# Local attention and feed-forward of two layers: four blocks with barriers against one block with interleaved turns

## The chip, the cores and the metric

The kernel runs on one core of one Trainium2 chip. The metric is the device time of one execution in microseconds; the median of three runs is 2442.8 us.

## What is computed

The input x has 4 batches of 1024 rows of 128 numbers. Two layers each do `x = x + s * silu(g)`, where s is an attention and g a second branch, both of the layer-normed x. The change touches g of the first layer only, which is itself a small model of two layers:

```python
for l in range(2):
    h = shift_token(x)                  # second half of the columns from the row before
    q, k, v = split(h @ wqkv)           # 8 heads of 64
    q, k = rotary_xpos(l2norm(q) * qs, l2norm(k) * ks)
    x = x + local_attention(q, k, v) @ wo   # each window of 64 rows sees itself and the one before
    h = layernorm(shift_token(x)) @ w1 + b1
    a, g = split(h)                     # 341 each
    x = x + (a * gelu(g)) @ w2 + b2
```

## The kernel before

`build` (L2597) runs seven stages by `phase` (L2606): each has its own block, and at its end come a barrier of all engines, the clearing of its semaphores and a second barrier. The stages are: the first attention with its projections; local attention (L1233) and feed-forward (L1630) of layer 0; the same two of layer 1; the middle stage with the second attention; and the end. Each engine runs its own program, in order; semaphores connect them. SyncE issues the DMAs of these stages, also in order.

**Local attention** works on 32 tiles of 128 rows. It reads `stream[layer]` from DRAM and writes `mid`. It is a hand-made pipeline over turns n = -8 to 31 (`turns`): in turn n the engines do step k of tile n + k, with k from 5 (load, transpose, project q and k, square, rotary products, rotate) over 4 (norms and GpSimd's power and multiply, project v), 3 (turn q and k round, shift the values by DMA), 2 (scores, maxima, exponentials) and 1 (turn the probabilities, multiply by the values, normalize) to 0 (turn the output, project it, add x at L1614, store). So turns -8 to -6 are empty, turns -5 to -1 fill the pipeline, and from turn 27 on it drains. VectorE's order in a turn is: maxima(n+2) L1595, norms(n+4) L1567 and L1569, finish(n) L1614, normalize(n+1, 0) L1604 and L1606, products(n+5) L1586 to L1589, normalize(n+1, 1). TensorE's is: scores(n+2), turn_out(n) L1469, turn_probs(n+1) L1446, transpose_stream(n+5) L1386, project_out(n) L1475, project_qk(n+5) L1394, values(n+1, 0) L1460, turn_qk(n+3), project_v(n+4), values(n+1, 1). GpSimd does normalize(n+4) L1364 and L1368 and rotate(n+5) L1358. SyncE does load_shifted(n+5) L1315, shift_values(n+3), store(n) L1326, load(n+4) L1321. PSUM has eight banks, of which attention uses all.

**Feed-forward** works on 8 chunks of 512 rows. It reads `mid` and writes `stream[layer + 1]`, in turns n = -4 to 7 with steps k = 4 (load_shifted L1663), 3 (norm on VectorE, L927 to L943, with the root on GpSimd L1687 between), 2 (turn_stream L1707, the ScalarE copy L1742), 1 (hidden: 12 matmuls L1719, gelu on ScalarE, product on VectorE L1782; the bias on GpSimd L1693) and 0 (output L1729, addition L1790, store L1674). TensorE's order in a turn is hidden(n+1), turn_stream(n+2), output(n); VectorE's is post(n+1), finish(n), norm(n+3).

All turns of these stages are written out; there is no loop at run time.

Of the kernel before, what the change touches and what calls it, by code (L numbers as in the profile page):

```python
# [9 lines left out]
ALU = mybir.AluOpType  # L10
ACT = mybir.ActivationFunctionType
AX = mybir.AxisListType
# [58 lines left out]
class Stage:  # L71
# [20 lines left out]
    def run(self, nc):  # L92

        with nc.Block() as block:
# [20 lines left out]
            @block.vector  # L115
            def _(dve):
                for program in self.on_vector:
                    program(dve)

# [849 lines left out]

def chunk_turns(eng, stages):  # L970
# [262 lines left out]
def local_attention(nc, sem, arena, bank, identf, identb, layer, stream, mid, constants):  # L1233
# [9 lines left out]
    mark = arena.at  # L1243
# [20 lines left out]
    p = [arena.f32(HEADS, P) for _ in range(2)]  # L1264
# [25 lines left out]
    def turns(eng, turn):  # L1290

        for q in (-2, -1):
            for r in range(R4):
                turn(q, r)
        for q in range(LOOP):
            for r in range(R4):
                turn(q, r)
        for q in (LOOP, LOOP + 1):
            for r in range(R4):
                turn(q, r)  # L1300

    with nc.Block() as block:

        @block.sync
        def _(sp):
            def rows(q, r):

                return (R4 * q + r) * P + q // (TB // R4)

            def load_shifted(q, r):  # L1310

                if later(q):
                    sp.wait_ge(s["ht0"], R4 * (q - 1) + r + 1)
                for lo, hi, at in ((0, D // 2, 1), (D // 2, D, 0)):
                    sp.dma_start(hs[r][:, lo:hi], stream[bass.ds(layer, 1), bass.ds(rows(q, r) + at, P), lo:hi].rearrange(  # L1315
                        "a r d -> (a r) d")).then_inc(s_h[r], 16)

            def load(q, r):
                if later(q):
                    sp.wait_ge(s["out"], R4 * (q - 1) + r + 1)  # L1320
                sp.dma_start(xs[r], stream[bass.ds(layer, 1), bass.ds(rows(q, r) + 1, P), :].rearrange(  # L1321
                    "a r d -> (a r) d")).then_inc(s_x[r], 16)

            def store(q, r):
                sp.wait_ge(s["out"], R4 * q + r + 1)
                sp.dma_start(mid[bass.ds(rows(q, r) + 1, P), :], outs[r]).then_inc(s_o[r], 16)  # L1326

            def shift_values(q, r):

                n = R4 * q + r  # L1330
                sp.wait_ge(s["v"], n + 1)
                sp.dma_start(vs[r][0:DH], v[(r - 1) % R4][DH:P]).then_inc(s_vs[r], 16)
                sp.dma_start(vs[r][DH:P], v[r][0:DH]).then_inc(s_vs[r], 16)

            def turn(q, r):
                for k, what in ((5, load_shifted), (3, shift_values), (0, store), (4, load)):
                    if staged(q, r, k):
                        what(*staged(q, r, k))

            turns(sp, turn)  # L1340
            for r in range(R4):
                sp.wait_ge(s_o[r], 16 * TILES // R4)

        @block.gpsimd
        def _(pool):
            n = 0
            ones = [(piece[:, :, DH:VW], 1.0) for piece in v]
            for piece, value in ((kt[1], 0.0), (v[R4 - 1], 0.0), (power, -0.5), *ones):
                nc.gpsimd.memset(piece, value).then_inc(s["clear"], 1)
                n += 1  # L1350
                pool.wait_ge(s["clear"], n)

            def rotate(q, r):

                n = R4 * q + r
                pool.wait_ge(s["t1"], 3 * (n + 1))
                pool.wait_ge(s["qk"], n)
                nc.gpsimd.tensor_tensor(rot, t1, t2, ALU.add).then_inc(s["rot"], 1)  # L1358

            def normalize(q, r):  # L1360

                n = R4 * q + r
                pool.wait_ge(s["clip"], n + 1)
                nc.gpsimd.tensor_tensor(rnorm, clipped, power, ALU.pow).then_inc(s["rn"], 1)  # L1364
                pool.wait_ge(s["rot"], n + 1)
                pool.wait_ge(s["rn"], n + 1)
                pool.wait_ge(s["turned"], n)
                nc.gpsimd.tensor_tensor(  # L1368
                    qk.rearrange("p w (h d) -> p (w h) d", d=DH), rot.rearrange("p w h d -> p (w h) d"),
                    rnorm.unsqueeze(2).broadcast_to([P, 2 * HEADS, DH]), ALU.mult).then_inc(s["qk"], 1)  # L1370

            def turn(q, r):
                for k, what in ((4, normalize), (5, rotate)):
                    if staged(q, r, k):
                        what(*staged(q, r, k))

            turns(pool, turn)

        @block.tensor
        def _(pe):  # L1380
            def transpose_stream(q, r):
                n = R4 * q + r
                pe.wait_ge(s_h[r], 32 * (q + 1))
                if later(n):
                    pe.wait_ge(s["v"], n - 1)
# [1405 lines left out]
```

## Time and profile before

| | |
|---|---|
| runs | 2447.13, 2440.6, 2442.8 us; median 2442.8 |
| profiled execution | 2443.96 us, of which the span from first to last instruction is 2442.2 |
| mean granted TensorE clock | 0.954 |
| first DMA of local attention, layer 0 | 780.87 us |
| first DMA of feed-forward, layer 0 | 1085.48 us |
| first DMA of local attention, layer 1 | 1174.39 us |
| first DMA of feed-forward, layer 1 | 1479.78 us |
| first DMA of the stage after | 1568.18 us |

Times are from the start of the span. PE is TensorE's matmuls, PEld its weight loads, DVE VectorE, ACT ScalarE, POOL GpSimd, SPq the queue of SyncE, which issues DMAs. In a timeline row stand the start, the duration, the engine, the line, what is written and read, how many instructions were merged, and in brackets the idle time before and what ended it. The granted clock is 1.00 at 2.4 GHz and 0.50 at 1.2 GHz.

### The profile page before, as it was taken

To read this page: it belongs to the slowest core of one execution; us is meant where nothing else is said; L and a number is where in the kernel's file an instruction comes from. 1 tells how busy PE (TensorE), PEld (TensorE's weight loads), DVE (VectorE), ACT (ScalarE), POOL (GpSimd) and SP (SyncE) were. 2 spreads that over 40 slices of the span, in tenths; PEclk is the share of its full clock that TensorE was granted. 3 is DMA by queue.
4 is the path that set the end of the run, shared out by engine and by line. 5 is a ranking of instruction groups with operands and counts; after the bars stand their busy time and mean duration, and the time that the engine had idled before them with its cause. 6 is when DMAs were issued, how large, how long until landed. Compare 5 with 4: busy or idle time off the path is not lost. (4 is left out here: it accounts for less than half of the span.)

```text
span 2442.2 us, 50929 instructions
## 1 busy us (share of the span) xinstructions
PE 2214.3 (91%) x19444; PEld 1006.9 (41%) x19444; DVE 1616.5 (66%) x2380; ACT 1466.7 (60%) x2939; POOL 747.6 (31%) x888
## 2 busy tenths in 40 slices
PE   4489999999998999979799997687999999999997
PEld 2212222222222677755477774443322223622224
DVE  6599999999993777746577765444665554155542
ACT  1249999999997677743477772253444445344443
POOL 2201111000000988832588861200111222023212
PEclk9779999999999999989899998897999999999998
DMA  4723111111110222212122222278212212412112
GB/s 136 196 81 93 27 49 31 44 39 35 45 24 6 55 58 56 56 47 71 46 56 56 56 52 64 74 213 241 77 27 52 57 48 76 132 35 66 39 27 69
DMA packets 202738, 165.42 MB, mean 68 GB/s; under 512 B 55495, under 2 KB 173185, under 8 KB 202369
## 3 DMA queue, kind: packets, MB, share of 16 engines
q1 hardware_dynamic: 196697, 154.43, 23.7%
q0 software_dynamic: 2048, 4.20, 0.7%
q10 hardware_dynamic: 3752, 3.54, 0.6%
q8 instruction: 155, 2.54, 0.4%
q14 instruction: 86, 0.70, 0.1%
HBM read 89.87 MB, written 54.53 MB: 59 GB/s over the span
## 5 line engine op out<-in xcount | busy, mean ns | idle before, releaser
L501 DVE TENSOR_REDUCE arena<-banks 128x1 f32<-128x1024 f32 x512 | 589.3, 1216 | 24.0 <-PE banks L359 23.2
L456 ACT ACTIVATE arena<-banks 128x512 f32<-128x512 f32 x1024 | 552.3, 598 | 36.7 <-PE banks L382 27.1
L843 ACT ACTIVATE arena<-banks 128x512 f32<-128x512 f32 x512 | 277.9, 594 | 351.1 <-PE banks L758 351.1
L866 DVE TENSOR_REDUCE arena<-banks 128x1 f32<-128x1024 f32 x256 | 312.9, 1224 | 261.6 <-PE banks L722 259.3
L394 PE MATMUL banks<-arena 128*32 128x256 f32 x4096 | 327.6, 392 | 13.3 <-ACT arena L472 13.3
L359 PE MATMUL banks<-arena 48*128 48x512 bf16 x1024 | 322.4, 394 | 17.6 <-DVE arena L501 14.7
L382 PE MATMUL banks<-arena 51*128 51x512 bf16 x1024 | 316.3, 384 | 2.7 <-DMA arena<-arena 1.7
L751 PE MATMUL banks<-arena 32*128 32x512 f32 x1024 | 298.5, 644 | 0.8 <-DVE arena L2455 0.8
L722 PE MATMUL banks<-arena 32*128 32x512 f32 x1024 | 295.2, 667 | 2.9 <-DVE arena L866 1.9
L768 PE MATMUL banks<-arena 128*64 128x512 f32 x1024 | 275.7, 617 | 0.0
L1364 POOL TENSOR_TENSOR arena<-arena 128x16 f32<-128x16 f32 x64 | 186.4, 2913 | 51.5 <-DVE arena L1569 50.4
L289 POOL TENSOR_TENSOR arena<-arena 128x16 f32<-128x16 f32 x32 | 7.0, 220 | 565.3 <-DVE arena L501 332.8
L672 POOL TENSOR_TENSOR arena<-arena 128x8 f32<-128x8 f32 x32 | 7.5, 234 | 550.8 <-DVE arena L866 550.8
L394 PEld LDWEIGHTS banks<-arena 128*32 128x32 f32 x4096 | 81.7, 108 | 219.7 <-issue 115.9
L751 PEld LDWEIGHTS banks<-arena 32*128 32x128 f32 x1024 | 84.7, 184 | 207.8 <-ACT arena L843 167.7
L1358 POOL TENSOR_TENSOR arena<-arena 128x1024 f32<-128x1024 f32 x64 | 151.3, 2364 | 26.0 <-issue 16.8
L382 PEld LDWEIGHTS banks<-arena 51*128 51x128 bf16 x1024 | 65.1, 94 | 206.8 <-ACT arena L456 174.1
L1534 ACT ACTIVATE arena<-banks,arena 128x128 f32<-128x128 f32 x512 | 139.7, 402 | 0.2 <-DVE arena L1595 0.2
L1394 PE MATMUL banks<-arena 128*128 128x512 f32 x256 | 129.3, 630 | 11.3 <-DVE arena L1589 8.9
L1368 POOL TENSOR_TENSOR arena<-arena 128x1024 f32<-128x1024 f32 x64 | 121.9, 1905 | 19.1 <-PE banks L1411 17.4
L1548 ACT ACTIVATE arena<-banks 128x512 f32<-128x512 f32 x64 | 38.4, 600 | 123.2 <-PE banks L1469 123.2
L1460 PEld LDWEIGHTS banks<-arena 128*64 128x64 f32 x2048 | 70.4, 137 | 96.3 <-issue 90.9
(221 smaller groups left out, 3504.1 us busy)
## 6 DMA issues: line engine op xcount, KB each, us to landing
arena<-arena SPq DMA_DIRECT2D x128, 132.0 KB, 2.6
v<-arena SPq DMA_DIRECT2D x64, 256.0 KB, 3.5
arena<-v SPq DMA_DIRECT2D x32, 512.0 KB, 3.6
arena<-qk SPq DMA_DIRECT2D x64, 256.0 KB, 4.6
qk<-arena SPq DMA_DIRECT2D x64, 128.0 KB, 2.4
stream<-arena SPq DMA_DIRECT2D x24, 256.0 KB, 2.3
arena<-qk SPq DMA_DIRECT2D x62, 96.0 KB
arena<-in_L_attn_x SPq DMA_DIRECT2D x16, 256.0 KB, 3.5
```

Of the source, the lines that this page charges most:

```text
L359: ins = nc.tensor.matmul(wide(k)[:, CW * keys:CW * (keys + 1)], Q[s][RT * r:RT * r + KP, half, hp, P * t:P * (t + 1)], K[s][RT * r:RT * r ...
L382: nc.tensor.matmul(stbank(e), K[s][rows, c // CT, hp, P * (c % CT):P * (c % CT + 1)], Q[s][rows, half, hp, :], start=True, stop=True).then ...
L394: ins = nc.tensor.matmul(acc[M * h:M * (h + 1), cols], V[s][:, c, M * h:M * (h + 1)], probs[:, (heads * g + h) % RING, cols], start=(c == ...
L456: nc.scalar.activation(probs[:, which % RING, :], stbank(e), ACT.Exp, scale=scale).then_inc(s_exp, 1)
L501: nc.vector.tensor_reduce(rowmax[half][:, at:at + 1], wide(k), AX.X, ALU.max).then_inc(s_jobdone, 1)
L722: ins = nc.tensor.matmul(wide(n)[:, CW * keys:CW * (keys + 1)], Q[s][rows, at:at + P], K[s][rows, CW * keys:CW * (keys + 1)], start=True, ...
L751: nc.tensor.matmul(stbank(n), K[s][at:at + hd, P * c:P * (c + 1)], Q[s][at:at + hd, CW * half:CW * (half + 1)], start=True, stop=False, ti ...
L768: last = nc.tensor.matmul(acc[M * h:M * (h + 1), :], V[s][:, c, M * h:M * (h + 1)], probs[:, step_of(h, c) % RING, :], start=(c == 0), sto ...
L843: nc.scalar.activation(probs[:, n % RING, :], stbank(n), ACT.Exp, scale=scale).then_inc(s_exp, 1)
L866: nc.vector.tensor_reduce(rowmax[half][:, h, t:t + 1], wide(n), AX.X, ALU.max).then_inc(s_jobdone, 1)
L1358: nc.gpsimd.tensor_tensor(rot, t1, t2, ALU.add).then_inc(s["rot"], 1)
L1364: nc.gpsimd.tensor_tensor(rnorm, clipped, power, ALU.pow).then_inc(s["rn"], 1)
```

## The change

The four stages become one `phase`, `layers`. `local_attention` and `feed_forward` no longer open blocks of their own: they register programs on a common `stage`, and these programs are generators that yield after each turn. `Interleaved.run` plays them on each engine by one written list, in which 0 is attention of layer 0, 1 feed-forward of layer 0, 2 attention of layer 1 and 3 feed-forward of layer 1. The first step of a program runs what stands ahead of its turns too, and one step more than there are turns runs what stands behind them. The bodies of the turns stay as they are.

By the list, feed-forward's turn -4 comes after attention's turn 20, its turn -3 after turn 28, its turn -2 after turn 30, its turn -1 after turn 31. Attention of layer 1 has its turns -8 to -5 after feed-forward's turn 6, then comes feed-forward's turn 7, then attention's turn -4, then SyncE's wait for feed-forward's last stores, then the rest. The passage in layer 1 is as that in layer 0.

Waits take the place of the barriers (`earlier`): a load waits for the stores of the rows it reads; the first transposes and products wait until the stage ahead has done with their PSUM banks; GpSimd's fills at the start of layer 1's attention wait for chunk 5 of feed-forward.

So that both kinds of stage have their buffers at once, feed-forward takes the first 11,000 words of the arena and attention what follows; `sq`, `t1`, `t2` and one of the two `p` lie in the half of `wide` that is not used yet, `rot` and `qk` where the raw tables were. The semaphores of the four stages are cleared at once at the end.

```diff
+class Interleaved(Stage):
+    def run(self, nc, order, loads):
+        def play(programs, eng, turns):
+            steps = [program(eng) for program in programs]
+            for which in turns:
+                next(steps[which], None)
...
+            def _(sp):
+                play(self.on_sync, sp, loads)
...
+def chunk_steps(stages):
+    for q in range(-2, B):
+        for r in range(2):
+            for k, what in stages:
+                if chunk(q, r, k):
+                    what(*chunk(q, r, k))
+            yield
...
-    sq = arena.f32(2 * HEADS, DH)
+    sq = spare.f32(2 * HEADS, DH)
-    t1, t2, rot = arena.f32(2, HEADS, DH), arena.f32(2, HEADS, DH), arena.f32(2, HEADS, DH)
-    qk = arena.f32(2, INNER)
+    t1, t2, rot = spare.f32(2, HEADS, DH), spare.f32(2, HEADS, DH), dead.f32(2, HEADS, DH)
+    qk = dead.f32(2, INNER)
-    p = [arena.f32(HEADS, P) for _ in range(2)]
+    p = [arena.f32(HEADS, P), spare.f32(HEADS, P)]
...
+    def stored(eng, b, z):
+        for r in range(R4):
+            eng.wait_ge(s_o[r], 16 * (2 * b + z + 1))
+    def turn_free(pe):
+        pe.wait_ge(s["sq"], TILES)
+        pe.wait_ge(s["t1"], 3 * TILES)
+    def hidden_free(pe):
+        pe.wait_ge(s["v"], TILES)
+        pe.wait_ge(s["pta"], 2 * TILES)
+        pe.wait_ge(s["e"], HEADS * TILES)
+    def output_free(pe):
+        pe.wait_ge(s["out"], TILES)
+    earlier = stage.past
+    stage.past = dict(stored=stored, turn=turn_free, hidden=hidden_free, output=output_free)
...
+            if earlier:
+                earlier["stored"](sp, q)
...
+        if earlier:
+            earlier["done"](pool)
...
+            if earlier and n == 0:
+                earlier["banks"](pe)
...
+    def stored(eng, q):
+        eng.wait_ge(s_o[q % 2], 16 * (q // 2 + 1))
+    def done(eng):
+        eng.wait_ge(s["out"], CHUNKS - 2)
+    def banks(pe):
+        pe.wait_ge(s["u"], BLOCKS * CHUNKS)
+    def output_free(pe):
+        pe.wait_ge(s["out"], CHUNKS)
...
-        for layer in range(2):
-            phase(local_attention, identf, identb, layer, stream, mid, constants)
-            phase(feed_forward, identf, layer, mid, stream, constants)
+        def layers(nc, sem, arena, bank):
+            mark, stage = arena.at, Interleaved()
+            stage.past = None
...
+            for layer in range(2):
+                arena.at = mark
+                spare.at, dead.at = spare_at, constants.raw_at
+                arena.at = feed_at = mark + FEED
+                local_attention(nc, stage, sem, arena, spare, dead, bank, identf, identb, layer, stream, mid, constants)
+                arena.at = mark
+                feed_forward(nc, stage, sem, arena, bank, identf, layer, mid, stream, constants)
...
+            order = [0] * 29 + [1] + [0] * 8 + [1] + [0] * 2 + [1] + [0] + [1] * 4 + [0] + [1] * 4
+            order += [2] * 4 + [1] + [2] + [1] + [2] * 24 + [3] + [2] * 8 + [3] + [2] * 2 + [3] + [2] + [3] * 4 + [2] + [3] * 6
+            stage.run(nc, order, order)
+        phase(layers)
```

## Rows read from the trace of the kernel before

**Rows 1.** The page, part 1: busy us, share of the span, instructions.
```profile
PE 2214.3 (91%) x19444; PEld 1006.9 (41%) x19444; DVE 1616.5 (66%) x2380; ACT 1466.7 (60%) x2939; POOL 747.6 (31%) x888
```

**Rows 2.** Busy us of each engine by stretches, with instructions, granted clock, DMA share.
```profile
780.87:841.50 60.63, 49.49 (x528) 30.58 (x530) 42.73 (x60) 33.08 (x83) 48.80 (x27) 0.90 0.20 47
841.50:1050.00 208.50, 208.50 (x2876) 152.24 (x2872) 151.81 (x291) 152.75 (x386) 173.85 (x74) 1.00 0.23 56
...
1085.48:1113.00 27.52, 18.41 (x61) 9.72 (x62) 13.62 (x48) 7.74 (x10) 5.64 (x6) 0.72 0.31 76
...
1113.00:1158.50 45.50, 42.51 (x202) 25.69 (x201) 31.78 (x91) 14.21 (x20) 11.29 (x10) 1.00 0.27 76
```

**Rows 3.** Timeline of VectorE, passage of layer 0: start, us, instruction, idle before.
```profile
1046.32 0.29 DVE L1614 TENSOR_TENSOR arena<-banks,arena 128x128 f32<-128x128 f32 x1
...
1054.93 0.29 DVE L1614 TENSOR_TENSOR arena<-banks,arena 128x128 f32<-128x128 f32 x1
...
1065.37 0.42 DVE L1606 TENSOR_TENSOR arena<-banks,arena 128x256 f32<-128x256 f32 x1
...
1067.09 1.29 DVE L1595 TENSOR_REDUCE arena<-banks 128x4 f32<-128x512 f32 x2 [1.30 <-PE banks L1432]
...
1069.52 0.29 DVE L1614 TENSOR_TENSOR arena<-banks,arena 128x128 f32<-128x128 f32 x1 [1.14 <-PE banks L1475]
...
1082.12 0.29 DVE L1614 TENSOR_TENSOR arena<-banks,arena 128x128 f32<-128x128 f32 x1 [3.38 <-PE banks L1475]
...
1088.55 0.87 DVE L927 BATCH_NORM_STATS2 arena<-arena 128x6 f32<-128x128 f32 x4 [6.14 <-DMA arena<-mid]
...
1091.68 1.11 DVE L943 TENSOR_SCALAR arena<-arena 128x128 f32<-128x128 f32 x4 [1.18 <-POOL arena L1687]
...
1113.05 0.69 DVE L1790 TENSOR_TENSOR arena<-banks,arena 128x512 f32<-128x512 f32 x1 [2.06 <-PE banks L1729]
```

**Rows 4.** Timeline of the other engines in the same stretch.
```profile
1085.48 8.26 SPq L1663 DMA_DIRECT2D arena<-mid  x6
...
1094.83 8.35 PE L1719 MATMUL banks<-arena 128*114 128x512 f32 x12 [0.87 <-ACT arena L1742]
...
1104.49 5.41 PE L1719 MATMUL banks<-arena 128*114 128x512 f32 x12 [0.87 <-ACT arena L1742]
```

**Rows 5.** Timeline of VectorE, passage of layer 1.
```profile
1464.61 0.29 DVE L1614 TENSOR_TENSOR arena<-banks,arena 128x128 f32<-128x128 f32 x1 [1.14 <-PE banks L1475]
...
1476.44 0.29 DVE L1614 TENSOR_TENSOR arena<-banks,arena 128x128 f32<-128x128 f32 x1 [2.60 <-PE banks L1475]
...
1506.55 0.69 DVE L1790 TENSOR_TENSOR arena<-banks,arena 128x512 f32<-128x512 f32 x1 [2.06 <-PE banks L1729]
```

**Rows 6.** Busy us by stretches of 2 us, end of layer 0's attention.
```profile
1078.00:1080.00 2.00, 0.72 (x7) 0.42 (x4) 0.61 (x2) 0.51 (x1) 0.00 (x0) 1.00 0.03 8
1080.00:1082.00 2.00, 1.86 (x8) 1.65 (x8) 0.00 (x0) 0.09 (x1) 0.00 (x0) 0.58 0.00 0
```

**Rows 7.** Timeline of all engines, feed-forward of layer 0 to attention of layer 1.
```profile
1166.31 0.69 DVE L1790 TENSOR_TENSOR arena<-banks,arena 128x512 f32<-128x512 f32 x1 [1.87 <-PE banks L1729]
...
1167.14 2.92 PE L1729 MATMUL banks<-arena 114*128 114x128 f32 x24 [0.87 <-DVE arena L1790]
...
1170.10 0.69 DVE L1790 TENSOR_TENSOR arena<-banks,arena 128x512 f32<-128x512 f32 x1 [3.10 <-PE banks L1729]
...
1174.39 1.76 SPq L1315 DMA_DIRECT2D arena<-stream  x4
...
1176.70 0.45 PE L1386 MATMUL banks<-arena 128*128 128x128 f32 x1 [6.65 <-DMA arena<-stream]
...
1177.58 3.78 PE L1394 MATMUL banks<-arena 128*128 128x512 f32 x4 [0.43 <-ACT arena L1496]
...
1185.02 2.35 POOL L1358 TENSOR_TENSOR arena<-arena 128x1024 f32<-128x1024 f32 x1 [8.65 <-issue]
...
1192.57 2.35 POOL L1358 TENSOR_TENSOR arena<-arena 128x1024 f32<-128x1024 f32 x1
```

More of the change, by code:

```diff
@@ new lines, in _, with rows, load_shifted, load @@
+    @stage.sync
+    def _(sp):
+        def rows(q, r):
+            return (R4 * q + r) * P + q // (TB // R4)
+        def load_shifted(q, r):
+            if later(q):
+                sp.wait_ge(s["ht0"], R4 * (q - 1) + r + 1)
+            if earlier:
+                earlier["stored"](sp, q)
+            for lo, hi, at in ((0, D // 2, 1), (D // 2, D, 0)):
+                sp.dma_start(hs[r][:, lo:hi], stream[bass.ds(layer, 1), bass.ds(rows(q, r) + at, P), lo:hi].rearrange(
+                    "a r d -> (a r) d")).then_inc(s_h[r], 16)
+        def load(q, r):
+            if later(q):
+                sp.wait_ge(s["out"], R4 * (q - 1) + r + 1)
+            sp.dma_start(xs[r], stream[bass.ds(layer, 1), bass.ds(rows(q, r) + 1, P), :].rearrange(
+                "a r d -> (a r) d")).then_inc(s_x[r], 16)
+        def store(q, r):
+            sp.wait_ge(s["out"], R4 * q + r + 1)
+            sp.dma_start(mid[bass.ds(rows(q, r) + 1, P), :], outs[r]).then_inc(s_o[r], 16)
+        def shift_values(q, r):
+            n = R4 * q + r
+            sp.wait_ge(s["v"], n + 1)
+            sp.dma_start(vs[r][0:DH], v[(r - 1) % R4][DH:P]).then_inc(s_vs[r], 16)
+            sp.dma_start(vs[r][DH:P], v[r][0:DH]).then_inc(s_vs[r], 16)
+        def turn(q, r):
+            for k, what in ((5, load_shifted), (3, shift_values), (0, store), (4, load)):
+                if staged(q, r, k):
+                    what(*staged(q, r, k))
+        yield from turns(turn)
+        for r in range(R4):
+            sp.wait_ge(s_o[r], 16 * TILES // R4)
@@ new lines, in _, with turned, gates @@
+    @stage.scalar
+    def _(act):
+        def turned(b, z):
+            n = 2 * b + z
+            act.wait_ge(s["t"], n + 1)
+            if later(b):
+                act.wait_ge(s["a"], 2 * BLOCKS * (n - 1))
+            nc.scalar.activation(ht[z], bank[0], ACT.Identity, bias=ln_sb[:, 1:2], scale=ln_sb[:, 0:1])\
+                .then_inc(s["ht"], 1)
+        def gates(b, z):
+            n = 2 * b + z
+            for k in range(BLOCKS):
+                act.wait_ge(s["a"], 2 * BLOCKS * n + 2 * k + 1)
+                act.wait_ge(s["u"], BLOCKS * n)
+                r = size[k]
+                nc.scalar.activation(gate[0:r, k, :], bank[2 + 2 * k][0:r, :], ACT.Gelu, bias=b1_sb[0:r, 1, k:k + 1])\
+                    .then_inc(s["gate"], 1)
+        yield from chunk_steps(((1, gates), (2, turned)))
@@ L2594 @@
 ARENA = 49000
+FEED = 11000
 def build(nc, t, out, stop=99):
```

769 lines of the change are left out of this document (372 added, 397 removed).

## The prediction

> **What bounds the kernel now.** I read the page first. TensorE is busy for 91% of the span and no other engine for more than 66% [rows 1]. That is an average over seven stages; the change touches the four in the middle (local attention and feed-forward of two layers, from 780.87 to 1568.18 us by the table above), so the next view is the busy time by stretches. In the steady part of local attention TensorE is busy for all of 208.5 us at the full granted clock, GpSimd for 173.85, and the other two for about 152 [rows 2]; the steady part of feed-forward is 42.5 of 45.5 us TensorE. There nothing but less TensorE work would help, and the change has none. The two other stretches of the same group are the ends of stages: the first 27.5 us of feed-forward hold 18.4 us of TensorE at a mean clock of 0.72, and the first 60.6 us of local attention 49.5 at 0.90. The reader is to see that all time the change can win lies in these ends.
>
> How large are they? One tile of local attention costs 8.61 us in the steady part (the end additions of tiles 26 and 27 start at 1046.32 and 1054.93 [rows 3]), one chunk of feed-forward 45.5/5 = 9.1 us [rows 2]. 64 tiles and 16 chunks make 551 + 146 = 697 us, of the 787.3 that the four stages take. The other 90 us are filling, draining and barriers at four starts and four ends. The first start and the last end stay. Three passages are left: A (attention to feed-forward, layer 0), B (feed-forward to attention of layer 1) and C (as A, layer 1).
>
> **The edits that cost nothing.** The steady turns issue the same instructions in the same order, so I leave 8.61 and 9.1 us alone. Buffers get other addresses; no row connects a duration to an address. SyncE waits once more per load of layer 1, for stores that ended long ago; its queue has slack in each turn. The feed-forward's first step comes after attention's turn 20 and issues only two loads (some 0.44 us each to issue, as in passage B below) into a queue that serves a turn of 8.61 us; its GpSimd fill of four columns fits in that engine's 34.65 idle us of 208.5 [rows 2]. Without that cover each would cost about 1 us once. The order of functions on ScalarE keeps one change of table per passage, as now.
>
> **Passage A.** Before: the end addition of tile 29 starts at 1069.52, of tile 31 at 1082.12; the next stage's first DMA is issued at 1085.48, its first norm starts at 1088.55, and the first chunk's end addition comes at 1113.05, from where the steady rate holds [rows 3, 4]. So the time from tile 29's addition to chunk 0's is 43.53 us. What replaces it, step by step:
> 1. Norm 0 comes on VectorE after turn 28, whose last instruction ends at 1065.37 + 0.42 = 1065.79. Its data was loaded eight turns ago. It takes 1091.68 + 1.11 - 1088.55 = 4.24 us, with the wait for GpSimd's root inside (GpSimd is free by then). Behind it wait the maxima of tile 31, which start at 1067.09 now and would start at 1070.05, and behind these tile 29's addition: 1070.05 + 1.29 = 1071.34, 1.82 us later than now. That addition frees the bank for the next product, so the whole drain shifts by 1.82.
> 2. From tile 29's addition to tile 31's are 12.60 us in A and 11.83 in C (1464.61 to 1476.44 [rows 5]); the difference of 0.77 is the last projection at the lower clock. I take 11.83 first. Chunk 0's four transposes fall in TensorE's wait for VectorE; the ScalarE copy after them delays the last one of the drain by 0.2. Norm 1 stands on VectorE ahead of tile 31's addition, which only delays a store. TensorE is free for chunk 0's hidden product at 1071.34 + 11.83 + 0.2 = 1083.4.
> 3. From there to the hidden product of chunk 1 were 1104.49 - 1094.83 = 9.66 us, of which 8.35 - 5.41 = 2.94 were the lower clock [rows 4]; so 6.7. From chunk 1's product to chunk 0's addition 1113.05 - 1104.49 = 8.56. Chunk 0's addition: 1098.7. VectorE has norm 1 done at about 1084.8, before it is wanted at 1089.
>
> At the full clock A gains 1113.05 - 1098.7 = 14.3 us.
>
> **Passage C** is the same steps. There tile 29's addition to chunk 0's are 1506.55 - 1464.61 = 41.94 us [rows 5], and become 1098.7 - 1069.52 = 29.2: a gain of 12.7 at the full clock.
>
> **The clock in A and C.** In the drain of A the granted clock had fallen to 0.58 in the stretch 1080 to 1082, after one in which TensorE was busy for 0.72 of 2.00 us [rows 6]; that is the step from 2.4 to 1.2 GHz, while the drain was still running. The new drain has 1.8 us more idle TensorE in it and lasts as long before the dense work comes. The terms: 2.94 if chunk 0's hidden product runs at the lower level, and up to four times the 0.77 of one projection if most of turns 30 and 31 do: 0 to 6 us per passage. I take 2.5 each, near the price of the hidden product, since the fall can come anywhere between tile 29 and the product.
> The Trainium skill (TensorE: Matmul & The Clock Gate, What's actually happening) says that the throttled level is the default and that activity releases it; by this the fall belongs to the thin drain and not to the barrier, so the change would not remove it. The trace agrees: 0.58 was granted before the last addition at 1082.12.
>
> **Passage B.** Before: tile 0's transpose 1176.70, GpSimd's first rotation 1185.02, the second 1192.57; from the first on GpSimd sets the filling (7.55 us a tile against the steady 8.61) [rows 7]. So the gain is how much earlier the second rotation comes.
> 1. SyncE's queue is in order: tile 0's loads stand behind the store of chunk 6, which waits for its addition, done at 1166.31 + 0.69 = 1167.0. Issue 0.4, then 2.31 us from issue to use (1174.39 to 1176.70): transpose at 1169.7. TensorE, which is through with chunk 6 when that addition starts, waits there with chunk 7's product queued behind it.
> 2. Transpose to rotation took 8.32 us at the lower clock; with the projection's 3.78 us in it halved, 6.4. First rotation at 1176.1 to 1178.0.
> 3. Chunk 7's product (2.92 us [rows 7]) runs meanwhile; its addition stands on VectorE behind the rotary products of tile 0, so it ends 0.7 after them. Tile 1's loads stand behind chunk 7's store: 0.7 + 0.4 + 2.31 = 3.4 us. Transpose of tile 1 at 1179.5 to 1181.4. Second rotation 6.4 to 8.3 later: 1185.9 to 1189.7, gain 6.7 to 2.9; if chunk 7's product at the lower clock ends after the rotary products, about 2. SyncE's wait for chunk 7's store to land hides behind the GpSimd pace.
>
> TensorE idles for 3.4 us twice here, so I take the lower clock in both and 3.0 of the bounds 2 to 6.7. GpSimd's seven fills of attention's start move beside chunk 7, where GpSimd has no more work, and cost nothing.
>
> **Sum.** 14.3 - 2.5 + 12.7 - 2.5 + 3.0 = 25.0 us. The profiled execution took 2443.96 us for a span of 2442.2, which is 1.2 above the median 2442.8; from the median I get 2417.8, say 2418.
>
> **Rivals.**
> - *The clock stays up.* For it: in C it did not fall before the last addition. 14.3 + 12.7 + 6.7 = 33.7, giving 2409. Against it: more idle time in the new drain.
> - *The clock is down in every passage.* 14.3 - 6 + 12.7 - 6 + 2 = 17, giving 2426.
> - *The overlap does not come about.* Drain and filling are chains of short steps over all engines; if the inserted work holds each chain by as much as it saves, what remains are the barriers: 1085.48 - 1082.41 = 3.1 in A and C, 1174.39 - 1170.79 = 3.6 in B, together 9.8, giving 2433. Against it: the chain above loses only 1.8 to norm 0. The same rival stands for the change not doing what it says.
> - *Slower: a steady turn gets longer.* The place is GpSimd in local attention, which now reads and writes moved buffers and is 83% busy. It decides from 20% longer instructions (208.5/173.85); to eat 25 us it takes 25/64 = 0.39 us a turn beyond that, and at 1 us a turn the time is 2442.8 - 25 + 64 = 2482. Nothing in the trace speaks for it.
>
> **How the numbers follow.** Forecast (20 to 30 us gained) 0.55, clock up 0.15, clock down 0.17, no overlap 0.07, longer turns 0.04, small rest 0.02. The range 2409 to 2430 covers the first three and part of the fourth and leaves out a little under 0.2; the likeliest case alone is 2413 to 2423. A measurement of this kernel can tell about 0.3% (7.3 us) from no change, so faster begins below 2435.5: 0.93 faster, 0.03 same, 0.04 slower.
>
> **What would show each step.** In the profile after: tile 29's addition about 1.8 us later after tile 28's than now, with a norm between; chunk 0's addition 29 to 32 us after tile 29's in both layers; chunk 0's hidden product at 5.4 us where the clock stayed up and 8.3 where not; in B a wait of TensorE for DMA before tile 0 and again before tile 1, and the second rotation 19 to 23 us after chunk 6's addition starts (now 26.3); steady turns of 8.61 and 9.1 us; 50.9 thousand instructions as before. The prediction is wrong if the drains take much longer than 12 us from tile 29 on, if tile 1's loads come later than chunk 7's store, or if a steady turn changes.

## The result

The changed kernel takes 2419.6 us (median of four runs, 2418.4 to 2423.6) against 2443.5 us for the kernel before (2440.6 to 2447.1); the ratio is 0.9899, with a 95% interval of 0.9884 to 0.9913. The kernel is 1.0% faster, clear of the measurement's width. The forecast of 2418 lies 1.6 us below the median. A second measurement on another occasion gave 0.9894 (0.9870 to 0.9917).

The profiled execution of the changed kernel took 2423.6 us, the slowest of its four. Its span is 2421.8 us, 20.4 less than the 2442.2 of the kernel before. The page's first part stands beside [rows 1]: the busy times hardly moved, so the change removed idle time and no work; the instructions are 50887. TensorE's 6.9 us more of busy time do not come from the changed stages: from the first tile's addition to the last chunk's it is busy for 674.0 us, where it was 678.8. They lie in the stages ahead of these (3.0 us more) and behind them (824.8 us against 816.1, at a mean granted clock of 0.94 against 0.96).

```profile
PE 2221.2 (92%) x19444; PEld 1009.8 (42%) x19444; DVE 1620.5 (67%) x2380; ACT 1467.4 (61%) x2939; POOL 746.7 (31%) x888
```

The steady stretches answer to [rows 2]: TensorE is busy for all of 208 us of attention at the full granted clock, and for 42.53 of the 45.5 us of five chunks.

```profile
842.00:1050.00 208.00, 208.00 (x2860) 151.29 (x2858) 150.42 (x289) 152.66 (x391) 173.75 (x74) 1.00 0.24 58
...
1101.57:1147.07 45.50, 42.53 (x201) 25.66 (x200) 31.83 (x91) 14.20 (x20) 11.28 (x10) 1.00 0.27 76
```

In all the line numbers below, what was L1614 (a tile's end addition) is L1679, L1790 (a chunk's end addition) L1879, L1595 (maxima) L1660, L1475 (output projection) L1540, L1719 (hidden product) L1806, L1386, L1394 and L1358 (transpose, q/k projection, rotation) L1449, L1457 and L1419, L1315 and L1674 (attention's loads, feed-forward's stores) L1374 and L1757.

**Passage A** answers to [rows 3]; VectorE's timeline:

```profile
1057.15 0.29 DVE L1679 TENSOR_TENSOR arena<-banks,arena 128x128 f32<-128x128 f32 x1
...
1064.57 0.29 DVE L1679 TENSOR_TENSOR arena<-banks,arena 128x128 f32<-128x128 f32 x1 [1.14 <-PE banks L1540]
...
1067.93 0.86 DVE L959 BATCH_NORM_STATS2 arena<-arena 128x6 f32<-128x128 f32 x4
...
1070.98 1.11 DVE L975 TENSOR_SCALAR arena<-arena 128x128 f32<-128x128 f32 x4 [1.11 <-POOL arena L1770]
1072.02 1.28 DVE L1660 TENSOR_REDUCE arena<-banks 128x4 f32<-128x512 f32 x2
1073.21 0.28 DVE L1679 TENSOR_TENSOR arena<-banks,arena 128x128 f32<-128x128 f32 x1
...
1080.68 0.29 DVE L1679 TENSOR_TENSOR arena<-banks,arena 128x128 f32<-128x128 f32 x1 [4.17 <-PE banks L1540]
...
1101.57 0.69 DVE L1879 TENSOR_TENSOR arena<-banks,arena 128x512 f32<-128x512 f32 x1 [2.07 <-PE banks L1818]
```

The reader is to see three things. Norm 0 (1067.93 to 1072.09, 4.16 us) stands ahead of tile 31's maxima, and tile 29's addition comes 8.64 us after tile 28's, where it was 7.18. Tile 30's comes 7.47 us after that, where it was 5.91. And chunk 0's addition comes 44.42 us after tile 27's, where it was 58.12: a gain of 13.7.

The second of these is the clock. The windows of the same stretch show a granted clock of 0.70 and 0.50 after two in which TensorE was busy for 0.36 and 1.01 of 2.00 us; the output projection that ran then took 1.63 us instead of 1.14. Chunk 0's hidden product, which took 8.35 us in [rows 4], ran at the full clock again.

```profile
1072.00:1074.00 2.00, 0.36 (x12) 0.39 (x14) 1.49 (x4) 1.27 (x5) 0.00 (x0) 1.00 0.00 0
1074.00:1076.00 2.00, 1.01 (x27) 0.76 (x23) 0.73 (x3) 0.91 (x4) 0.00 (x0) 1.00 0.11 33
1076.00:1078.00 2.00, 1.43 (x8) 1.43 (x9) 0.48 (x2) 0.45 (x1) 0.00 (x0) 0.70 0.00 0
1078.00:1080.00 2.00, 2.00 (x11) 2.00 (x10) 0.00 (x0) 1.35 (x3) 0.00 (x0) 0.50 0.00 0
```

```profile
1079.01 1.63 PE L1540 MATMUL banks<-arena 128*128 128x128 f32 x8
...
1086.39 5.31 PE L1806 MATMUL banks<-arena 128*114 128x512 f32 x12
```

**Passage C** answers to [rows 5]. Tile 27's addition is at 1434.35 and chunk 0's 45.33 us behind it, where it was 56.53 (1450.02 to 1506.55): a gain of 11.2. Here the clock cost more: tile 30's addition came 8.37 us after tile 29's, where it was 5.92.

```profile
1434.35 0.29 DVE L1679 TENSOR_TENSOR arena<-banks,arena 128x128 f32<-128x128 f32 x1
...
1450.42 0.28 DVE L1679 TENSOR_TENSOR arena<-banks,arena 128x128 f32<-128x128 f32 x1
...
1458.79 0.29 DVE L1679 TENSOR_TENSOR arena<-banks,arena 128x128 f32<-128x128 f32 x1 [4.62 <-PE banks L1540]
...
1479.68 0.69 DVE L1879 TENSOR_TENSOR arena<-banks,arena 128x512 f32<-128x512 f32 x1 [2.06 <-PE banks L1818]
```

**Passage B** answers to [rows 7]; all engines:

```profile
1154.81 0.69 DVE L1879 TENSOR_TENSOR arena<-banks,arena 128x512 f32<-128x512 f32 x1 [1.87 <-PE banks L1818]
1155.53 0.36 SPq L1757 DMA_DIRECT2D stream<-arena  x1
1155.93 1.00 SPq L1374 DMA_DIRECT2D arena<-stream  x2
1158.59 0.34 PE L1449 MATMUL banks<-arena 128*128 128x128 f32 x1 [3.82 <-DMA arena<-stream]
...
1159.35 3.35 PE L1457 MATMUL banks<-arena 128*128 128x512 f32 x4 [0.43 <-ACT arena L1561]
...
1166.13 0.68 DVE L1879 TENSOR_TENSOR arena<-banks,arena 128x512 f32<-128x512 f32 x1
1166.35 2.35 POOL L1419 TENSOR_TENSOR arena<-arena 128x1024 f32<-128x1024 f32 x1 [15.36 <-issue]
1166.84 0.37 SPq L1757 DMA_DIRECT2D stream<-arena  x1
1167.25 1.00 SPq L1374 DMA_DIRECT2D arena<-stream  x2
...
1169.70 0.47 PE L1449 MATMUL banks<-arena 128*128 128x128 f32 x1 [4.32 <-DMA arena<-stream]
```

Read from SyncE's queue: the store of chunk 6 waits for its addition, and the loads of tile 0 are issued behind it; the same with chunk 7 and tile 1. TensorE idles 3.82 and 4.32 us for these loads. The second rotation comes at 1177.91, 23.10 us after chunk 6's addition (26.26 before). By tile 2's addition, from where both kernels keep the steady rate, 64.21 us have passed (1219.02) against 68.38 before (1234.69): a gain of 4.2.

The three passages together gain 13.7 + 4.2 + 11.2 = 29.1 us. The span gained only 20.4. The rest lies outside them. The stage ahead ended 1.7 us later, attention's first filling took 0.5 more, and from the last chunk's addition of layer 1 to the end it is 885.1 us instead of 878.6; 0.5 of these 6.5 lie between that addition and the next stage's first DMA. What the other 6 are was asked below.

### The profile page after: what moved, and what is told of

It reads as the page before. It is cut to its first block and busy times, and to the rows that moved or that the text cites. A ratio compares the mean times of both kernels' runs of the same rounds, so it can differ in the third digit from the quotient of the medians.

```text
span 2421.8 us, 50887 instructions
## 1 busy us (share of the span) xinstructions
PE 2221.2 (92%) x19444; PEld 1009.8 (42%) x19444; DVE 1620.5 (67%) x2380; ACT 1467.4 (61%) x2939; POOL 746.7 (31%) x888
## 5 line engine op out<-in xcount | busy, mean ns | idle before, releaser
L1419 POOL TENSOR_TENSOR arena<-arena 128x1024 f32<-128x1024 f32 x64 | 151.4, 2366 | 37.2 <-issue 23.9
L1457 PE MATMUL banks<-arena 128*128 128x512 f32 x256 | 129.3, 630 | 8.3 <-DVE arena L1654 5.7
```

## The experiments

Nine variants of the changed kernel ran, and both kernels once more. The kernel before, measured beside each of them, had medians of 2443.5 to 2448.0 us, so kernels are better compared by their ratios than in microseconds, unless they were measured together; the passages, read from one profiled execution of each kernel, show more than the totals do. They were read as above: A and C from tile 27's addition to chunk 0's, B from chunk 6's addition to tile 2's. "Turn 30" is the time from tile 29's addition to tile 30's. "Sum gained" is against the kernel before.

| kernel | ratio to before (95%) | A | B | C | sum gained | turn 30 in A, C |
|---|---|---|---|---|---|---|
| before | | 58.12 | 68.38 | 56.53 | | 5.91, 5.92 |
| before, again | | 58.14 | 68.34 | 56.58 | -0.0 | 5.92, 5.91 |
| changed | 0.9899 (0.9884-0.9913) | 44.42 | 64.21 | 45.33 | 29.1 | 7.47, 8.37 |
| changed, again | 0.9894 (0.9870-0.9917) | 44.23 | 65.28 | 42.85 | 30.7 | 7.27, 5.90 |
| one block, in sequence | 0.9974 (0.9960-0.9988) | 55.53 | 66.01 | 57.56 | 3.9 | 5.91, 7.47 |
| B in sequence | 0.9901 (0.9875-0.9926) | 45.31 | 67.03 | 45.12 | 25.6 | 7.93, 8.17 |
| loads ahead | 0.9850 (0.9818-0.9883) | 44.19 | 54.33 | 45.15 | 39.4 | 7.25, 8.21 |
| norms behind the drain | 0.9928 (0.9903-0.9954) | 50.96 | 64.38 | 51.57 | 16.1 | 5.91, 5.92 |
| additional matmuls | 0.9881 (0.9864-0.9897) | 42.85 | 64.54 | 42.86 | 32.8 | 5.90, 5.90 |
| loads and matmuls | 0.9823 (0.9806-0.9839) | 42.85 | 54.62 | 42.85 | 42.7 | 5.90, 5.89 |
| norm early | 0.9910 (0.9890-0.9931) | 47.54 | 65.52 | 47.81 | 22.2 | 5.92, 5.91 |
| all three | 0.9864 (0.9847-0.9881) | 48.96 | 54.65 | 48.94 | 30.5 | 7.11, 7.10 |
| norm later | 0.9853 (0.9832-0.9874) | 46.46 | 55.42 | 43.98 | 37.2 | 8.51, 8.51 |

(The two with the early norm are read from tile 25's addition, less two steady turns of 8.61.)

**1. One block, in sequence.** What are the missing barriers worth alone?

```diff
-order = [0] * 29 + [1] + [0] * 8 + [1] + [0] * 2 + [1] + [0] + [1] * 4 + [0] + [1] * 4
+order = [0] * 41 + [1] * 11
...
-order += [2] * 4 + [1] + [2] + [1] + [2] * 24 + [3] + [2] * 8 + [3] + [2] * 2 + [3] + [2] + [3] * 4 + [2] + [3] * 6
+order += [1] * 2 + [2] * 41 + [3] * 13
```

> The changed kernel with its four programs played one after the other: one block and no barriers, but no turn of a stage among those of the stage ahead. It tells what the missing barriers are worth alone. By the figure I took for the barriers in the prediction (3.1 us in A and C, 3.6 in B) the kernel gains 9.8 us on the kernel before: about 2433. Rival: most of those 3.1 us is SyncE's wait for the last stores to land (128 KB transfers take about 2.3 us), which stays in SyncE's queue ahead of the next stage's loads; then a passage gains only about 1 us and the time is 2439 to 2441. Either way the last end addition of a stage to the next stage's first load shows it: near 0 us in the first case, about 2 to 2.5 in the second, against 3.1 to 3.6 before.

Measured 2442.5 us against 2447.8 for the kernel before, ratio 0.9974. The rival held. VectorE's last addition and SyncE's next load in A:

```profile
1082.46 0.29 DVE L1679 TENSOR_TENSOR arena<-banks,arena 128x128 f32<-128x128 f32 x1 [2.59 <-PE banks L1540]
...
1084.49 7.62 SPq L1746 DMA_DIRECT2D arena<-mid  x5
```

From the end of the addition to the load are 1.74 us, where they were 3.07; in B 2.36 instead of 3.60. So a barrier pair with its clearing is worth 1.3 us, and the rest is the last store on its way, which SyncE waits for with or without a barrier. The three passages gain 3.9 us in all, and interleaving earned the other 25.

In C of this execution turn 30 took 7.47 us instead of 5.92, at least 1.6 us lost, and the clock is the reason:

```profile
1464.00:1466.00 2.00, 1.87 (x9) 1.87 (x10) 0.08 (x1) 0.60 (x1) 0.00 (x0) 0.53 0.00 0
```

No norm stands in this drain. So the clock can fall in turn 30 without the pause that norm 0 makes; what that pause does to it is asked in the fourth and fifth experiments.

**2. B in sequence, A and C interleaved.**

```diff
-order += [2] * 4 + [1] + [2] + [1] + [2] * 24 + [3] + ...
+order += [1] * 2 + [2] * 4 + [2] + [2] * 24 + [3] + ...
```

> The changed kernel with passage B alone (feed-forward of layer 0 to attention of layer 1) played in sequence; A and C stay interleaved. It tells what interleaving earns in B. In the changed kernel the second rotation comes 23.10 us after chunk 6's addition, against 26.26 before. If interleaving earned it, it goes back to about 25.5 (only the barrier itself gone) and the kernel takes 3 us more than the changed one, about 2422.5. Rival: the missing barrier earned nearly all of it (3.6 us, as I put it in the prediction); then the second rotation stays at 22.7 to 23.3 and the time at 2419 to 2420.

Measured: the second rotation 24.99 us after chunk 6's addition, tile 2's addition 2.8 us later than in the changed kernel, 2423.3 us. So in B the barrier gave 1.3 us and interleaving about 2 to 3. The total does not show this: the ratio of 0.9901 is that of the changed kernel, 0.9899, within their intervals.

**3. SyncE's loads ahead.** SyncE alone gets a list of its own; in it attention's turns -8 to -4 of layer 1 come ahead of feed-forward's turns 6 and 7, whose first part is the store.

```diff
-stage.run(nc, order, order)
+loads = [0] * 29 + [1] + [0] * 8 + [1] + [0] * 2 + [1] + [0] + [1] * 4 + [0] + [1] * 3
+loads += [2] * 5 + [1] * 3 + [2] * 24 + [3] + [2] * 8 + [3] + [2] * 2 + [3] + [2] + [3] * 4 + [2] + [3] * 6
+stage.run(nc, order, loads)
```

> The changed kernel with SyncE's list alone reordered: the loads of tiles 0 and 1 of layer 1's attention are issued ahead of the stores of chunks 6 and 7; all other engines play the same order. Theory: in B the in-order queue of SyncE holds TensorE twice (3.82 and 4.32 us of idle time that a DMA ended). Then both waits go, the first rotation comes about 3.8 us earlier, the second follows at GpSimd's pace of 7.55 us, about 15.5 us after chunk 6's addition instead of 23.10, and the time falls by 7 to 7.8 us to about 2412. Rival 1: behind the second wait stands the rotary products' wait for chunk 7's addition on VectorE; then only the first 3.8 us are won, about 2416. Rival 2: the waits only hide GpSimd's or the clock's, no change, 2419 to 2420.

Measured 2410.2 us, ratio 0.9850 against the changed kernel's 0.9899. TensorE and GpSimd in B:

```profile
1144.94 1.99 SPq L1374 DMA_DIRECT2D arena<-stream  x4
...
1151.45 0.27 PE L1449 MATMUL banks<-arena 128*128 128x128 f32 x1
1151.65 0.69 DVE L1879 TENSOR_TENSOR arena<-banks,arena 128x512 f32<-128x512 f32 x1 [1.87 <-PE banks L1818]
...
1152.15 1.98 PE L1457 MATMUL banks<-arena 128*128 128x512 f32 x4 [0.43 <-ACT arena L1561]
...
1157.75 1.96 PE L1457 MATMUL banks<-arena 128*128 128x512 f32 x4 [0.82 <-ACT arena L1561]
1157.78 2.35 POOL L1419 TENSOR_TENSOR arena<-arena 128x1024 f32<-128x1024 f32 x1 [9.95 <-issue]
...
1165.33 2.36 POOL L1419 TENSOR_TENSOR arena<-arena 128x1024 f32<-128x1024 f32 x1
```

Both waits for DMA are gone, and the projections take 1.98 and 1.96 us instead of 3.35 and 3.78: the granted clock is 1.00 in both, where it had been 0.50 for most of each behind TensorE's pauses. (A wait of 2.23 us for tile 2's loads stays.) The second rotation comes 13.68 us after chunk 6's addition, 9.4 earlier, and tile 2's addition 9.9 earlier. The theory named the queue rightly and sized the gain at 7 to 7.8 us because it left out the clock. From the first rotation on, GpSimd's 7.55 us a tile set the filling.

**4. Norms behind the drain** (A and C).

```diff
-order = [0] * 29 + [1] + [0] * 8 + [1] + [0] * 2 + [1] + [0] + [1] * 4 + [0] + [1] * 4
+order = [0] * 29 + [1] + [0] * 11 + [1] * 6 + [0] + [1] * 4
```

> The changed kernel with the feed-forward's norms and first products behind the whole drain of attention in A and C; its first loads stay where they are and there is no barrier. It tells the cost of norm 0 in the drain (tile 29's addition came 1.46 us later) from what the overlap earns. Theory of the prediction: the drain is 1.46 us shorter, but the norm starts only behind tile 31's addition, 6.1 us earlier than with barrier and loads, so chunk 0's addition comes 37.4 us after tile 29's in A and 35.8 in C, against 28.36 and 29.26 in the changed kernel (29.8 and 30.7 with the shift): 7.6 + 5.1 us lost, about 2432. Rival: the shorter and denser drain keeps TensorE's clock up in turns 30 and 31 and at chunk 0's hidden product, which gives back up to 2.4 us in each passage and makes the loss 8 to 9 us, about 2428.

Measured 2430.0 us. Chunk 0's addition comes 36.37 (A) and 36.98 us (C) after tile 29's; against the changed kernel the passages lose 6.5 and 6.2, together 12.8 where the theory had 7.6 and 5.1, together 12.7; the sum agrees better than its parts. Turn 30 takes 5.91 and 5.92 again: with norm 0 out of the drain, the clock stayed up until then in both. (It then fell before the last output projection, 2.08 us in A.)

**5. Additional matmuls.** Is it the idle time that lets the clock fall? The kernel does all its work and ten more matmuls, whose result nobody reads:

```diff
 def values(q, r, j):
     n = R4 * q + r
+    if n == TILES - 2:
+        pe.wait_ge(s["t1"], 3 * TILES)
+        for _ in range((8, 2)[j]):
+            nc.tensor.matmul(bank[1], identb, mask[:, 0:CW], start=True, stop=True)
```

> The changed kernel with ten additional matmuls (512 columns, bf16, into a bank that nobody reads any more) on TensorE in tile 30's step, eight before its first half and two before its second, in both layers; all else is computed as before. In the changed kernel TensorE idles while VectorE computes norm 0, the granted clock then falls to 0.50 in the stretch 1078 to 1080, and tile 30's addition comes 7.47 (A) and 8.37 us (C) after tile 29's instead of 5.91. Theory: TensorE's idle time lets the clock fall and the matmuls, which lie in that idle time, keep it up: tile 30's addition 5.9 to 6.3 us after tile 29's, chunk 0's 26.8 to 27.2 after tile 29's (28.36 and 29.26 now), 1.3 to 2.3 us won in each passage, about 2416. Rival: norm 0 sets these times and not the clock; then the additional matmuls either change nothing or add up to 10 times their own 0.2 to 0.4 us, 2420 to 2424.

Measured 2417.6 us, ratio 0.9881. The windows of A and TensorE's timeline; the additional matmuls are L1517, of which nine have a record:

```profile
1070.00:1072.00 2.00, 1.79 (x22) 0.93 (x21) 1.13 (x4) 1.72 (x7) 0.00 (x0) 1.00 0.03 9
1072.00:1074.00 2.00, 1.10 (x18) 0.58 (x16) 1.06 (x4) 0.46 (x2) 0.00 (x0) 1.00 0.08 23
1074.00:1076.00 2.00, 1.88 (x16) 1.83 (x17) 0.07 (x1) 1.19 (x3) 0.00 (x0) 1.00 0.00 0
```

```profile
1069.30 1.67 PE L1517 MATMUL banks<-arena 128*128 128x512 bf16 x7
...
1071.81 0.60 PE L1517 MATMUL banks<-arena 128*128 128x512 bf16 x2
...
1075.49 1.14 PE L1544 MATMUL banks<-arena 128*128 128x128 f32 x8
```

Turn 30 takes 5.90 us in both layers, chunk 0's addition comes 26.79 us after tile 29's in both, and tile 29's addition still comes 8.65 us after tile 28's. So the 1.6 us (A) and 2.5 us (C) of turn 30 were the clock and the 1.46 us were the norm, and work put into TensorE's pause is free here and holds the clock up. In the total the 4 us show only beside the measurement's width: the ratios 0.9881 and 0.9899 have intervals that overlap.

All profiles together show how often the clock fell. With norm 0 after turn 28 and nothing in the pause, turn 30 took 7.25 to 8.37 us in seven of eight drains (the changed kernel twice, experiments 2 and 3) and 5.90 in one, at a granted clock of 1.00 throughout. With the matmuls in that pause it took 5.89 or 5.90 in all four (experiments 5 and 6). With neither the norm nor the matmuls there (the kernel before twice, experiments 1, 4 and 7) it took 5.91 or 5.92 in nine of ten and 7.47 in one. So the pause makes the fall likely, and is neither needed for it nor sure to bring it.

**6. Loads and matmuls together.**

> The changed kernel with both edits: SyncE's loads of tiles 0 and 1 of layer 1's attention ahead of chunks 6's and 7's stores (alone: second rotation 13.68 us after chunk 6's addition instead of 23.10, 2410.2 us), and the additional matmuls in tile 30's step of both layers. If the two act in different passages and do not touch each other, the gains add: 2410 less 3 to 4 is about 2406.5. If the clock is not what makes tile 30 late, it stays at 2410 to 2412.

Measured 2403.6 us, ratio 0.9823 (0.9806 to 0.9839): the fastest kernel here; the changed one's interval begins at 0.9870, above its end. The passages gain 42.7 us; the two edits add (10.3 and 3.7 us on top of 29.1 would be 43.1), as they lie in different passages.

**7. Norm early**: the step with norm 0 after attention's turn 25, in a steady turn.

```diff
-order = [0] * 29 + [1] + [0] * 8 + [1] + [0] * 2 + [1] + ...
+order = [0] * 29 + [1] + [0] * 5 + [1] + [0] * 5 + [1] + ...
```

> The changed kernel with the step that holds norm 0 placed after attention's turn 25 instead of 28 in both layers, so in a steady turn, where TensorE is never idle and VectorE is idle for about 2.25 us of 8.61. It tells whether the drain was the right place. Theory: the norm's 4.2 us exceed VectorE's idle time by 1.9, so tile 26's or 27's addition comes 1.9 us late; tile 29's comes again 7.2 us after tile 28's (8.64 now), the drain is as dense as in the kernel before, and its clock stays up until tile 30's addition, 5.91 us behind. In sum -1.9 + 1.46 + 1.56 (A) and + 2.45 (C): 1 to 2 us a passage won, about 2416. Rival 1: TensorE's queue holds enough other work in a steady turn that the norm costs nothing; then 3 to 4 us a passage are won, about 2412.5. Rival 2: the norm holds the chain of a steady turn by its whole length of 4.2 us; then about 1 to 0 lost, 2420 to 2422.

Measured 2426.4 us, ratio 0.9910. In microseconds that is slower than all that was expected; by the ratio it is 2421 to 2422 beside the changed kernel's 2419.6, and the intervals overlap. What decides are the passages. VectorE, GpSimd and TensorE around the norm:

```profile
1043.12 2.37 POOL L1419 TENSOR_TENSOR arena<-arena 128x1024 f32<-128x1024 f32 x1
1043.35 0.86 DVE L959 BATCH_NORM_STATS2 arena<-arena 128x6 f32<-128x128 f32 x4
...
1044.24 1.27 DVE L965 TENSOR_TENSOR arena<-arena 128x8 f32<-128x8 f32 x1
...
1048.55 1.28 DVE L1660 TENSOR_REDUCE arena<-banks 128x4 f32<-128x512 f32 x2
...
1051.10 0.29 DVE L1679 TENSOR_TENSOR arena<-banks,arena 128x128 f32<-128x128 f32 x1
...
1051.53 1.14 PE L1525 MATMUL banks<-arena 128*64 128x65 f32 x16 [3.67 <-DVE arena L1679]
```

Tile 26's addition comes 13.42 us after tile 25's (8.61 in a steady turn), tile 27's 9.95 after that. The norm takes 5.3 us here, and it holds the turn by 4.8, nearly its whole length: the maxima wait, behind them the norms and the end addition, and TensorE idles 3.67 us. Then the granted clock is 0.50 (1050 to 1056), and the next turn takes 1.3 us longer. Rival 2 had the mechanism and not the size. The drain behind it is as dense as expected (turn 30 at 5.91), but A and C lose 3.1 and 2.5 us in all against the changed kernel. That VectorE is busy for 73% of a steady turn says nothing of how long a step may stand in it; its pauses of 1.95 and 0.30 us are waits for TensorE, and each is followed by work that TensorE wants at once.

**8. All three**: the loads ahead, the additional matmuls and the early norm.

> The changed kernel with three edits: norm 0 after attention's turn 25, the additional matmuls in tile 30's step, and SyncE's loads of tiles 0 and 1 ahead of the stores of chunks 6 and 7. If the norm's place and the matmuls cure the same fall of the clock, it is as fast as the loads and the early norm alone, and the matmuls may even cost their 2 to 3 us; if the matmuls cure it and the norm's place wins the 1.46 us besides, it is 1 to 3 us faster than the kernel with the loads and the matmuls, about 2404.

Measured 2415.0 us; 11.4 slower than the loads and matmuls without the early norm. Turn 30 takes 7.1 us here: where TensorE has no pause for them, the ten matmuls cost 1.2 us.

**9. Norm later**: the fastest kernel, with norm 0 after turn 29.

> The fastest kernel so far (SyncE's loads of tiles 0 and 1 ahead of two stores, ten additional matmuls in tile 30's step; 2403.6 us) with norm 0 after attention's turn 29 instead of 28 in both layers. The maxima of tile 31 and tile 29's addition then come ahead of the norm, so tile 29's addition comes 7.2 us after tile 28's again (8.65 with the norm ahead of it). But then the reciprocals of tile 30, wanted 1.2 us after that addition, stand behind the norm's 4.2 us. Theory: what counts is by how much the norm exceeds VectorE's pause at its place. After turn 28 the pause before the maxima is 1.30 us and the maxima have some slack, so it costs 1.46; after turn 29 the pause is 0.87, so it costs 3.0 to 3.4, tile 30's addition comes 8.9 to 9.3 us after tile 29's (5.90 now), and the kernel loses 1.5 to 2 us in each passage, about 2407. Rival: the order of the two does not matter because TensorE waits as long in either, 2403 to 2404.

```profile
1070.67 0.29 DVE L1683 TENSOR_TENSOR arena<-banks,arena 128x128 f32<-128x128 f32 x1 [1.14 <-PE banks L1544]
1073.03 0.18 DVE L1673 RECIPROCAL arena<-banks 128x4 f32<-128x4 f32 x1 [2.06 <-PE banks L1529]
...
1075.10 0.86 DVE L959 BATCH_NORM_STATS2 arena<-arena 128x6 f32<-128x128 f32 x4
1078.15 1.11 DVE L975 TENSOR_SCALAR arena<-arena 128x128 f32<-128x128 f32 x4 [1.11 <-POOL arena L1774]
1079.18 0.28 DVE L1683 TENSOR_TENSOR arena<-banks,arena 128x128 f32<-128x128 f32 x1
```

Measured 2410.9 us. My expectation had the order wrong: tile 30's reciprocals stand ahead of the norm, and what waits behind it is tile 30's end addition. Turn 30 takes 8.51 us; 1.2 of that is the additional matmuls, which now stand ahead of work that is ready (the first reciprocal waits 2.06 us instead of 0.87), and the norm costs 8.51 - 5.91 - 1.2 = 1.4, as much as at its place after turn 28. What is lost in C (43.98 against 42.85) is therefore the 1.2 us of the matmuls. In A the clock fell as well, in front of the last output projection (2.08 us instead of 1.16) and chunk 0's product, which took 6.22 us.

**10 and 11. Both kernels again**, for what lies outside the passages.

> The kernel before once more, for the stages that the change does not touch. In the profile of the changed kernel the time from the last chunk's addition of layer 1 to the end of the span is 885.1 us, in that of the kernel before 878.6, although both run the same instructions there. If that differs from execution to execution, this profile shows another value between 875 and 885; if the change makes it longer, it shows 878.6 again.

> The changed kernel once more on the same chip as the others of this call. From chunk 7's addition of layer 1 to the end: 885.1 us again if it belongs to the change, something else between 875 and 885 if it belongs to the execution. The passages should repeat the first profile: 44.42 us from tile 27's addition to chunk 0's in A, 45.33 in C, the second rotation 23.1 us after chunk 6's addition.

Measured: 878.8 us from the last chunk's addition to the end in the kernel before, as in its first profile, but 875.8 in the changed one, which had shown 885.1. So the same program shows both; the 6 us are not a fixed cost of the change. In the other kernels, which run the same instructions there, this time was 875.0 once and 882.0 to 885.9 in all the rest. The stretch 150 to 175 us behind the addition shows it: in the nine long ones it ran at a granted clock of 0.63 to 0.75, in the two short ones at 0.96 and 0.99, and in the kernel before at 0.90 both times. TensorE was busy for the whole of it in each. The changed kernel's first profile, then its second:

```profile
1686.72:1711.72 25.00, 25.00 (x108) 9.16 (x104) 13.53 (x17) 7.60 (x14) 2.06 (x9) 0.64 0.28 104
```

```profile
1683.24:1708.24 25.00, 25.00 (x144) 8.47 (x139) 16.50 (x22) 12.02 (x23) 2.32 (x9) 0.96 0.15 59
```

Whether the new block makes the long case more frequent stays open: nine of eleven profiles with it show it, neither of two without it. The times without a profile fit the long case being the usual one: the two short profiles are each the fastest of their kernel's four executions (2410.8 us beside 2418.4 to 2424.0, and 2400.0 beside 2403.4 to 2404.1).

## Why the prediction was right, and where its steps were off

- **Bounds and steady turns.** Held: 8.61 and 9.1 us, full clock, the moved buffers cost nothing. The rival of a longer steady turn fell.
- **Norm 0 in the drain.** Held, a little too dear. Tile 29's addition came 1.46 us later (1.47 in C) instead of 1.82. The mechanism held: norm, maxima and addition stand back to back. The 0.36 are small overlaps that I had not counted: the norm took 4.16 instead of 4.24 us, it and the maxima each started 0.07 to 0.08 us before the instruction ahead had ended, and the addition started 1.19 us behind the maxima instead of 1.29.
- **The drain and chunk 0 at the full clock.** Worked out: chunk 0's addition 27.4 us after tile 29's new place. The additional matmuls showed 26.79, most of the difference in the drain: chunk 0's product started 11.6 us after tile 29's addition, where the prediction had 12.0. So at the full clock A gains 58.12 - 42.85 = 15.3 and C 13.7, where I had 14.3 and 12.7: 1.0 each too little. The mark that I gave, "29 to 32 us after tile 29's", was counted from the old place of that addition; measured from the new one it was 28.36 and 29.26, from the old one 29.8 and 30.7. The sign of being wrong, drains much longer than 12 us, did not come: chunk 0's product started 13.2 (A) and 14.1 us (C) after tile 29's addition, of which 1.6 and 2.5 were the clock.
- **The clock.** Put at 2.5 us a passage from bounds 0 and 6. It was 1.6 and 2.5 in the first profile, 1.4 and 0 in the second. That more idle TensorE in the drain brings the fall was argued in the prediction; the matmuls show it, as they fill the pause and leave all else as it is. It holds for how often the clock falls, not for each time: once it stayed up with the pause, and once it fell in a drain without a norm (experiment 1, 0.53). The size of 2.5 us a passage was a choice between bounds, near one of the four measured values and above the others. Of the places that I had named, it was turn 30, right behind TensorE's wait for norm 0, and not chunk 0's hidden product, by whose price I had chosen: that ran at 5.31 us. The Trainium skill (TensorE: Matmul & The Clock Gate, What's actually happening) has the throttled level as the default that activity releases. The 1.00 that was granted throughout with matmuls in the pause, against 0.50 in seven of eight drains without, agrees.
- **Passage B.** The in-order queue of SyncE held TensorE twice, at the places named, and the second rotation came 23.10 us after chunk 6's addition (19 to 23 forecast, so just past its end), with the lower clock at both projections as assumed. I took a gain of 3.0 there; it was 3.2 at the second rotation and 4.2 at tile 2's addition (3.1 in the second profile). The prediction read the queue as a given; the third experiment shows that 9.9 us more lay in it.
- **The barriers.** The rival "only the barriers" was put at 9.8 us, with 3.1, 3.1 and 3.6 for the barriers. This step failed: 1.3 us each are barrier, the rest is the landing of the last store. In sequence the passages gain 3.9 us, so that rival's time was some 2439, not 2433. It touched only the rival.
- **The sum.** 29.1 us in the passages against 25.0 forecast: A + 1.9, B + 1.2, C + 1.0. The median gained 23.9. That it met the forecast so closely is partly luck: the passages were put 4 to 6 us too low (29.1 and 30.7 measured), and the stage behind them, which the forecast left alone, took 3.4 to 7.3 us longer in nine of the eleven profiles with the change (whether the change causes that is open). In the second profile of the changed kernel, where it did not, the span was 33.7 us shorter than that of the kernel before.

## What to carry to other kernels

Where stages are interleaved, give each queue its own order: a load behind a store in an in-order queue inherits the wait of the store, and moving the loads of two tiles past two stores was worth 9.9 us, against the 13.7 and 11.2 of the interleaved passages. A step inserted on an engine costs what it exceeds the slack at its place by; where the work behind it is wanted at once, that is nearly its whole length; the busy share did not tell the two apart: the steady turn with VectorE at 73% lost 4.8 us to the norm that cost 1.46 in the drain. A pause of TensorE can cost twice, once as idle time and once as the lower clock behind it (1.3 to 2.5 us in seven of eight drains here), and useless matmuls in the pause take back the second part; out of a pause the same ten cost 1.2 us.

## What was unexpected in the hardware

- **VectorE beside GpSimd.** In the seventh experiment the norm's small addition L965 took 1.27 us and ended at 1045.51, when GpSimd's rotation, started 1.12 us ahead of it, ended at 1045.49; alone it took 0.17. The norm's last step L975 (four instructions of 128 columns) took 1.97 to 2.07 us wherever GpSimd's bias addition (1.27 us) ran beside it, and 1.11 or 1.12 without. The Trainium skill (SBUF — State Buffer, SBUF: two separate sides) has the port pair that the two share as a lock that the first to start holds to its end, for a VectorE instruction with two inputs in SBUF against a GpSimd one that reads SBUF. L965 and the rotation are such a pair; by this VectorE waits until the rotation has finished, and the 0.02 us between the two ends agree.
- **The fall of the clock is not the same in every execution.** The changed kernel had turn 30 at 8.37 us in C in one execution and at 5.90 in another, with the same instructions and the same pause in front.
- **A low clock with TensorE busy.** In the changed kernel's first profile the granted clock was 0.50 from 1676.72 to 1701.72, while TensorE was busy for 23.90 of these 25.00 us. Why it stayed down there was not asked.
